# Decay by ScalarE's softplus, gate as exp(-softplus(-x)), and the decay projection at the iteration's end, in a recurrent attention layer on 8 cores

## The chip, the cores and the metric

The kernel runs on the 8 cores of one Trainium2 chip, all with the same program. Each core works on one quarter of one of two sequences: it computes the whole recurrence up to its quarter (shorter histories are padded with zeros in front) and gives out 128 rows. The metric is the device time in microseconds of the slowest core. TensorE, VectorE, ScalarE, GpSimd and SyncE are called PE, DVE, ACT, POOL and SP in the profile.

## What is computed

For each of 16 heads (D = 128) over 512 positions, in float32:

```python
q = short_conv(x @ Wq, conv_q_w); k = ...; v = ...     # 4 taps, then silu
g = -exp(A_log) * softplus(x @ Wfa @ Wfb + dt_bias)    # decay, per channel
beta = sigmoid(x @ Wb)
# scan over t:  S = S * exp(g_t); u = (v_t - k_t S) * beta_t; S = S + k_t u; o_t = q_t S
o = rmsnorm(o, o_norm_w) * sigmoid(x @ Wga @ Wgb)      # the gate
out = x + (o @ Wo) * silu(moe(x))                      # x normalized ahead of all this
```

The scan is computed in chunks of 128 positions, with the triangular inverse built up over seven levels. The experts of `moe` (64 of them, two pairs per head's iteration) ride along in the same loop.

## The kernel before

Every engine has its own program, written out in order by hand, with semaphores between them: `after(engine, step, u)` waits until `step` of head `u` is done, and each engine runs its instructions strictly in the order of its list. All lists share one loop, `for i in range(HEADS + 4)`, and each head passes through it as a pipeline four deep: projections and convolutions of head i, silu, norms and decay of head i-1, levels and inverse of head i-2, and the chain through the four chunks (`solve`, `copy_u`, `grow`, `state`, `old`, `right`) of head i-3. One pass of the loop is called an iteration.

The steps that matter here:

- `project_g` (TensorE, L316) computes the decay's projection into the PSUM bank FB0. The same bank serves in turn the expert matrices `expert_gate_up` (L573, in two halves 0 and 1), `norm_k` (L352), `turn_k`, `turn_half`. `abs_z`, `relu_z` (ScalarE, L996, L1002) read it; `exp_z`, `square_z`, `log_z`, `small_z` (ScalarE) and `poly_z`, `select_z`, `decay_z` (VectorE, L688, L700, L706) make from it the decay's exponent `lz`; `exp_g` (ScalarE, L1031) gives E, the decay. `copy_e`, `decay_k`, `decay_q` on VectorE and `keys`, `total` on GpSimd read E.
- `silus` (ScalarE, L1053 to L1077) is a block: silu of the expert half `sg`, of `act_k`, `act_q`, `act_v`, the sigmoid of `gate`, and then a table load. ScalarE's functions lie in table sets; a load (ACT_TABLE_LOAD) brings one in. In the trace there are three loads per iteration, all in this block: ahead of the first silu (L1062), ahead of the sigmoid (L1076), and the one for logarithm and exponential at its end (L1077).
- `copy_w` l (L1110) copies what `inv_w` l (TensorE, L444, L449) computes, for `inv_t` l (L470, L475). `copy_u` c (L1126) copies what `solve` c (L527) computes; `grow` c (L540) needs it, then `state` c on VectorE, `old` c+1 (L510), `right` c+1 on VectorE, `solve` c+1.
- `level` l (L409, L412) is TensorE's product for level l; `level` 1 (L398) waits for VectorE's `fold` (L823 to L827), which stands near the end of a chain: `norm_k`, `log_k`, `rsqrt_k` (L1086), `unit_k` (L739), `decay_k`, `pair` on GpSimd, `level` 0, `fold`.

TensorE's order at the head of an iteration is `gate_up` half 0, `inv_w` 6, `level` 2, `inv_t` 6, `gate_up` half 1, `out_project`, `inv_w` 2, `solve` 0, `level` 3, `grow` 0, `inv_t` 2, `project_v` half 0, `expert_down`, `old` 1 and so on; `project_g` stands in the middle, between `inv_w` 4 and `grow` 2, and `norm_k` ahead of it.

Of the kernel before, what the change touches and what calls it, by code (L numbers as in the profile page):

```python
# [14 lines left out]
P = 128  # L15
# [19 lines left out]
SMALL = 2.0 ** -7  # L35
# [6 lines left out]
def build(nc, x_in, wproj, wout, wab, wrouter, wshared, wsh_down, wgu, wdown, consts_in, masks,  # L42
          beta_dram, route_dram, out):
    with ExitStack() as ctx:
# [15 lines left out]
        eps, lscale, ln_eps, one, poly_bias, small_bound = [consts[:, BI + n:BI + n + 1] for n in range(6)]  # L60
# [6 lines left out]
        exp_a_dt = sb("exp_a_dt", P, HEADS)  # L67
# [19 lines left out]
        relz, ez, lz, hz = [ring(n, 2, SEQ) for n in ("relz", "ez", "lz", "hz")]  # L87
        small = ring("small", 2, SEQ)
# [13 lines left out]
        def Pt(u):  # L102
# [23 lines left out]
        steps = """project_g abs_z relu_z exp_z log_z square_z small_z poly_z select_z decay_z exp_g copy_e  # L126
# [3 lines left out]
            gate_copy gate_sigmoid expert_gate expert_up expert_silu expert_hidden expert_weigh expert_down  # L130
# [177 lines left out]
        def _(pe):  # L308
            mm = pe.matmul

            def project_g(u):

                loaded(pe, d_wp, u)

                after(pe, "log_k", u - 1)
                mm(FB[0][:, :], weight(u, 6), fa[:, :], start=True, stop=True).then_inc(done["project_g"], 1)  # L316
# [247 lines left out]
            def expert_gate_up(u, g):  # L564
                if g == 0:
                    loaded(pe, d_gu, u)

                    after(pe, "copy_half", u - 2)
                    after(pe, "abs_z", u)
                    after(pe, "relu_z", u)  # L570
                for a in range(PPU):
                    for k in range(KT):
                        m = mm(FB[0][:, (g * PPU + a) * TAIL:(g * PPU + a + 1) * TAIL], gu[:, u % 2, a, k, g, :],  # L573
                               xT[:, k, T0:SEQ], start=k == 0, stop=k == KT - 1)
                m.then_inc(done[("expert_gate", "expert_up")[g]], 1)
# [52 lines left out]
            for i in range(HEADS + 4):  # L628

                if i == 1:  # L630
                    finish_prologue()
                if i == 2:

                    pe.wait_ge(pro_a, PA_ROUTE)
                    pe.wait_ge(pro_v, PV_END)
                run(expert_gate_up, i - 1, 0)
                run(inv_w, i - 3, 6)
                run(level, i - 2, 2)
                run(inv_t, i - 3, 6)
                run(expert_gate_up, i - 1, 1)  # L640
                run(out_project, i - 4)
                run(inv_w, i - 2, 2)
                run(solve, i - 3, 0)
                run(level, i - 2, 3)
                run(grow, i - 3, 0)
                run(inv_t, i - 2, 2)
                run(project_v, i, 0)
                run(expert_down, i - 2)
                run(old, i - 3, 1)
                run(level, i - 2, 4)  # L650
                run(solve, i - 3, 1)
# [24 lines left out]
                run(level, i - 1, 1)  # L676
                run(turn_half, i - 2)
                run(project_q, i)
                run(out_norm, i - 3)

        @block.vector
        def _(ve):
            stt, ts, tt = ve.scalar_tensor_tensor, ve.tensor_scalar, ve.tensor_tensor

            def poly_z(u):

                after(ve, "square_z", u)
                stt(hz(u), hz(u), 13.0 / 16, ez(u), ALU.add, ALU.mult).then_inc(done["poly_z"], 1)  # L688
# [6 lines left out]

            def select_z(u):
                after(ve, "poly_z", u)
                after(ve, "small_z", u)
                after(ve, "log_z", u)
                ve.copy_predicated(lz(u), small(u).bitcast(U32), hz(u)).then_inc(done["select_z"], 1)  # L700

            def decay_z(u):

                after(ve, "select_z", u)
                after(ve, "relu_z", u)
                stt(lz(u), lz(u), neg_exp_a[:, u:u + 1], relz(u), ALU.mult, ALU.subtract)\  # L706
                    .then_inc(done["decay_z"], 1)
# [189 lines left out]
            ts(neg_exp_a[:, :], exp_a[:, :], -1.0, None, ALU.mult)  # L897
            tt(exp_a_dt[:, :], exp_a[:, :], dt_bias, ALU.mult).then_inc(pro_v, 1)
# [13 lines left out]
            for i in range(HEADS + 4):  # L912
# [76 lines left out]
        def _(ac):  # L989
            A = ac.activation  # L990
            LOGEXP = "natural_log_exp_and_others"

            def abs_z(u):
                after(ac, "project_g", u)
                after(ac, "select_z", u - 2)
                A(ez(u), FB[0][:, :], ACT.Abs, bias=dt_bias[:, u:u + 1]).then_inc(done["abs_z"], 1)  # L996

            def relu_z(u):

                after(ac, "project_g", u)  # L1000
                after(ac, "decay_z", u - 2)
                A(relz(u), FB[0][:, :], ACT.Relu, bias=exp_a_dt[:, u:u + 1], scale=exp_a[:, u:u + 1])\  # L1002
                    .then_inc(done["relu_z"], 1)

            def exp_z(u):
                after(ac, "abs_z", u)
                A(ez(u), ez(u), ACT.Exp, scale=-1.0).then_inc(done["exp_z"], 1)

            def log_z(u):
                after(ac, "exp_z", u)  # L1010
                after(ac, "exp_g", u - 2)
                A(lz(u), ez(u), ACT.Ln, bias=one).then_inc(done["log_z"], 1)

            def square_z(u):

                after(ac, "exp_z", u)
                after(ac, "select_z", u - 2)
                A(hz(u), ez(u), ACT.Square, bias=poly_bias, scale=3.0 ** -0.5).then_inc(done["square_z"], 1)

            def small_z(u):  # L1020

                after(ac, "exp_z", u)
                after(ac, "select_z", u - 2)
                A(small(u), ez(u), ACT.Relu, scale=-1.0, bias=small_bound).then_inc(done["small_z"], 1)

            def exp_g(u):
                after(ac, "decay_z", u)
# [3 lines left out]
                A(E(u)[:, 0:SEQ], lz(u), ACT.Exp).then_inc(done["exp_g"], 1)  # L1031
# [21 lines left out]
            def silus(u):  # L1053

                if u == 0:
# [106 lines left out]
            for i in range(HEADS + 4):  # L1162
                run(copy_w, i - 3, 6)
                run(out_rsqrt, i - 4)
                run(square_z, i - 1)
                run(log_z, i - 1)
                run(small_z, i - 1)
                run(copy_w, i - 2, 2)
                run(copy_u, i - 3, 0)
                run(silus, i - 1)  # L1170
                run(copy_u, i - 3, 1)
                run(copy_w, i - 2, 3)
                run(tap_v, i)
                run(exp_g, i - 1)
# [6 lines left out]
                run(abs_z, i)  # L1181
                run(relu_z, i)
# [200 lines left out]
```

## Time and profile before

| | us |
|---|---|
| median of 3 runs | 537.97 |
| lowest, highest | 534.12, 538.01 |
| span of the profiled execution, slowest core (core 3) | 536.2 |
| span of the other cores | 522.3 to 533.4 |

The page gives the span of each core's instructions in one profiled execution and no further time of that execution; the runs' times are those of other executions. The mean granted clock of core 3 is 0.938 of the full one, that of core 0 0.965. In the steady part, from about 112 us to 510 us on core 3, each iteration is a repetition of the last. Before it lies the ramp (normalisation, shared projections, routing, and iterations 0 to 2, in which the pipeline fills), behind it the iterations 16 to 19, in which it runs empty. A row of a timeline gives start, duration, engine, line, operation, and in brackets the idle time of the engine before it and what ended that; a duration can overlap the next instruction's start, so spacing is read from starts.

### The profile page before, as it was taken

To read this page: it belongs to the slowest core of one execution; us is meant where nothing else is said; L and a number is where in the kernel's file an instruction comes from. 1 tells how busy PE (TensorE), PEld (TensorE's weight loads), DVE (VectorE), ACT (ScalarE), POOL (GpSimd) and SP (SyncE) were. 2 spreads that over 40 slices of the span, in tenths; PEclk is the share of its full clock that TensorE was granted. 3 is DMA by queue.
4 is the path that set the end of the run, shared out by engine and by line. 5 is a ranking of instruction groups with operands and counts; after the bars stand their busy time and mean duration, and the time that the engine had idled before them with its cause. 6 is when DMAs were issued, how large, how long until landed. Compare 5 with 4: busy or idle time off the path is not lost.

```text
span 536.2 us, 11798 instructions; the slowest of 8 cores (522.3 to 536.2 us)
## 1 busy us (share of the span) xinstructions
PE 484.3 (90%) x3797; PEld 381.4 (71%) x3797; DVE 418.8 (78%) x1002; ACT 308.6 (58%) x626; POOL 232.0 (43%) x382
## 2 busy tenths in 40 slices
PE   0786599999999999999999999999999999988974
PEld 0442476977878787868796968787878778776842
DVE  2452669379797979797979798989899897978521
ACT  2157264465858485757575766667675848572122
POOL 4203336136363636353536273645455454637200
PEclk9987688589999999999999999999999999999965
DMA  7304930310404040303040312212030401000000
GB/s 216 113 0 84 252 122 2 81 39 2 128 2 129 2 129 2 130 1 129 2 112 19 83 47 47 84 26 106 7 124 2 149 21 31 2 11 1 12 1 10
DMA packets 17291, 32.97 MB, mean 61 GB/s; under 512 B 1472, under 2 KB 8640, under 8 KB 17104
## 3 DMA queue, kind: packets, MB, share of 16 engines
q1 hardware_dynamic: 17232, 32.22, 21.2%
q8 instruction: 32, 0.52, 0.4%
q14 instruction: 27, 0.22, 0.1%
HBM read 32.02 MB, written 0.20 MB: 60 GB/s over the span
## 4 chain that ended last, share of the span: by engine, by line
PE 45%; DVE 32%; issue 14%; ACT 6%; DMA 1%; POOL 1%; DVEq 1%; POOLq 0%; ACTq 0%
PE FB L573 7%; PE LV L409 6%; DVE KpQ L772 4%; PE LV L398 3%; PE IA L470 3%; DVE KpQ L753 3%; PE IA L444 3%; PE FB L332 3%; DVE act_v L722 3%; PE ACC L581 2%; PE FB L343 2%; PE IA L449 2%; PE IA L475 2%; DVE Tt L810 2%; DVE kn L739 2%
## 5 line engine op out<-in xcount | busy, mean ns | idle before, releaser
L1241 POOL TENSOR_TENSOR Ks<-Ks,tot 128x256 f32<-128x256 f32 x96 | 68.7, 715 | 197.1 <-PE LV L409 138.2
L1110 ACT ACTIVATE W<-IA 128x256 f32<-128x256 f32 x80 | 30.6, 383 | 102.9 <-PE IA L449 61.4
L782 DVE COPY_PREDICATED Bt<-mask,LV 128x256 f32<-128x256 uint32 x80 | 34.4, 430 | 41.0 <-PE LV L409 41.0
L409 PE MATMUL LV<-KpQ,Ks 128*128 128x64 f32 (+1 forms) x384 | 54.9, 288 | 0.0
L470 PE MATMUL IA<-Tt,W 128*128 128x64 f32 x384 | 49.9, 274 | 1.3 <-ACT W L1110 1.2
L409 PEld LDWEIGHTS LV<-KpQ,Ks 128*128 128x128 f32 x384 | 49.3, 200 | 1.1
L444 PEld LDWEIGHTS IA<-T,Bt 128*128 128x128 f32 x384 | 48.7, 195 | 1.4 <-issue 0.6
L470 PEld LDWEIGHTS IA<-Tt,W 128*128 128x128 f32 x384 | 47.6, 195 | 3.0 <-ACT W L1110 3.0
L444 PE MATMUL IA<-T,Bt 128*128 128x64 f32 x384 | 49.2, 272 | 0.1
L772 DVE TENSOR_TENSOR KpQ<-KpQ,tot 128x320 f32<-128x320 f32 x96 | 48.1, 502 | 0.0
L573 PE MATMUL FB<-xT,gu 128*128 128x128 f32 x256 | 40.3, 308 | 4.5 <-issue 4.5
L573 PEld LDWEIGHTS FB<-xT,gu 128*128 128x128 f32 x256 | 35.7, 216 | 6.0 <-issue 5.1
L810 DVE COPY_PREDICATED Tt<-mask,IA 128x256 f32<-128x256 uint32 x80 | 34.8, 434 | 5.2 <-PE IA L470 3.1
L722 DVE SCALAR_TENSOR_TENSOR act_v<-FB,wpc,act_v 128x511 f32<-128x511 f32 (+2 forms) x48 | 35.4, 736 | 1.1 <-ACT act_v L1041 1.0
L714 DVE SCALAR_TENSOR_TENSOR act_k<-FB,wpc,act_k 128x511 f32<-128x511 f32 (+2 forms) x48 | 35.4, 737 | 0.2 <-ACT act_k L1036 0.2
L323 PE MATMUL FB<-xT,wpc 128*128 128x512 f32 x64 | 35.4, 645 | 0.0
L332 PE MATMUL FB<-xT,wpc 128*128 128x512 f32 x64 | 35.1, 636 | 0.0
L1228 POOL TENSOR_TENSOR tot<-tot 128x160 f32<-128x160 f32 (+2 forms) x96 | 33.7, 352 | 2.5
L839 DVE STREAM_TRANSPOSE T<-Tt 128x512 f32<-128x512 f32 x48 | 33.9, 705 | 0.6
L1218 POOL TENSOR_TENSOR Ks<-kn,bb 128x512 f32<-128x512 f32 x16 | 22.2, 1388 | 28.0 <-DVE kn L739 19.7
L1126 ACT ACTIVATE U<-CHB 128x128 f32<-128x128 f32 x64 | 17.5, 273 | 22.2 <-PE CHB L527 21.5
L540 PEld LDWEIGHTS CHB<-U,ksT 128*128 128x128 f32 x96 | 16.4, 201 | 17.5 <-ACT U L1126 10.7
(176 smaller groups left out, 1202.7 us busy)
## 6 DMA issues: line engine op xcount, KB each, us to landing
wpc<-wproj SPq DMA_DIRECT2D x16, 518.0 KB, 4.8
gu<-wgu SPq DMA_DIRECT2D x16, 512.0 KB, 6.5
dw<-wdown SPq DMA_DIRECT2D x16, 256.0 KB, 5.3
bb<-beta_rows SPq DMA_DIRECT2D x16, 256.0 KB, 5.5
wbc<-route_rows SPq DMA_DIRECT2D x2, 1024.0 KB, 12.6
wo<-wout SPq DMA_DIRECT2D x16, 128.0 KB, 6.2
mask<-masks SPq DMA_DIRECT2D x1, 1120.0 KB, 12.0
xw<-x SPq DMA_DIRECT2D x1, 512.0 KB, 6.9
```

The lines of the kernel that those rows point to most:

```text
L323: m = mm(FB[1][:, :], weight(u, 2 + k), xT[:, k, :], start=k == 0, stop=k == KT - 1)
L332: m = mm(FB[2][:, :], weight(u, 4 + k), xT[:, k, :], start=k == 0, stop=k == KT - 1)
L409: m = mm(to, chunk(Ks(u), c), q, start=True, stop=True)
L444: m = mm(split(bank_w[:, c * HALF:(c + 1) * HALF], s), chunk(Bt(u, l), c), first(chunk(T(u), c), s), start=True, stop=True)
L470: m = mm(split(bank_t[:, c * HALF:(c + 1) * HALF], s), chunk(W(u), c), second(chunk(Tt(u), c), s), start=True, stop=True)
L573: m = mm(FB[0][:, (g * PPU + a) * TAIL:(g * PPU + a + 1) * TAIL], gu[:, u % 2, a, k, g, :], xT[:, k, T0:SEQ], start=k == 0, stop=k == KT - 1)
L714: stt(act_k(u)[:, j:SEQ], FB[1][:, 0:SEQ - j], tap_of(u, 1, TAPS - 1 - j), act_k(u)[:, j:SEQ], ALU.mult, ALU.add).then_inc(done[f"conv_k{j ...
L722: stt(act_v(u)[:, j:SEQ], FB[2][:, 0:SEQ - j], tap_of(u, 2, TAPS - 1 - j), act_v(u)[:, j:SEQ], ALU.mult, ALU.add).then_inc(done[f"conv_v{j ...
L772: tt(q, q, by.to_broadcast([P, (EXT - lo) // (2 * s), s]), ALU.mult).then_inc(done[f"queries{l}"], 1)
L782: ve.copy_predicated(second(Bt(u, l), s), split(mask[:, l, 0:SEQ // 2].bitcast(U32), s), split(bank[:, 0:SEQ // 2], s))
L810: ve.copy_predicated(second(Tt(u), s), split(mask[:, l, 0:SEQ // 2].bitcast(U32), s), split(src, s))\
L1241: tt(k, k, by.to_broadcast([P, hi // (2 * s), s]), ALU.mult).then_inc(done[f"keys{l}"], 1)
```

## The change

The decay's softplus is computed by one ScalarE instruction, `plus_z`, straight from FB0, and `exp_g` takes the factor -exp(A_log) as its scale. The six ScalarE and three VectorE instructions of the old way go. The gate is exp(-softplus(-x)): `gate_plus` and `gate_exp` instead of the sigmoid. `gate_plus` stands beside `plus_z`, `gate_exp` behind `rsqrt_k`. Table loads are now placed by hand: softplus ahead of `plus_z`, silu ahead of `silus`, logarithm and exponential at the block's end; three per iteration.

The order changes too. ScalarE: `plus_z` and `gate_plus` of head i-1 run at the start of iteration i behind `copy_w` 6; `silus` moves from behind `copy_u` 0 to ahead of it; `exp_g` moves ahead of `tap_v`; `out_rsqrt` moves to the end of the iteration before. TensorE: `project_g` moves to the end of the iteration; `gate_up` half 0 moves behind `inv_t` 6 and `out_project` and waits for `plus_z` of its own iteration; half 1 moves behind `inv_w` 2.

```diff
@@ TensorE, project_g
                 after(pe, "log_k", u - 1)
+                after(pe, "copy_half", u - 2)
                 mm(FB[0][:, :], weight(u, 6), fa[:, :], start=True, stop=True).then_inc(done["project_g"], 1)
@@ TensorE, expert_gate_up
-                    after(pe, "copy_half", u - 2)
-                    after(pe, "abs_z", u)
-                    after(pe, "relu_z", u)
+                    after(pe, "plus_z", u)
@@ TensorE, order in the loop
-                run(expert_gate_up, i - 1, 0)
                 run(inv_w, i - 3, 6)
                 run(level, i - 2, 2)
                 run(inv_t, i - 3, 6)
+                run(out_project, i - 4)
+                run(expert_gate_up, i - 1, 0)
+                run(inv_w, i - 2, 2)
                 run(expert_gate_up, i - 1, 1)
-                run(out_project, i - 4)
-                run(inv_w, i - 2, 2)
                 run(solve, i - 3, 0)
                 run(level, i - 2, 3)
                 run(grow, i - 3, 0)
...
                 run(inv_w, i - 2, 4)
-                run(project_g, i)
                 run(grow, i - 3, 2)
...
                 run(out_norm, i - 3)
+                run(project_g, i)
@@ VectorE, order in the loop
-                run(poly_z, i - 1)
-                run(select_z, i - 1)
-                run(decay_z, i - 1)
@@ ScalarE
+            def plus_z(u):
                 after(ac, "project_g", u)
...
+                A(lz(u), FB[0][:, :], ACT.Softplus, bias=dt_bias[:, u:u + 1]).then_inc(done["plus_z"], 1)
+
+            def gate_plus(u):
+                after(ac, "gate_copy", u)
+                A(gate(u), gate(u), ACT.Softplus, scale=-1.0).then_inc(done["gate_plus"], 1)
+
+            def gate_exp(u):
+                after(ac, "gate_plus", u)
+                A(gate(u), gate(u), ACT.Exp, scale=-1.0).then_inc(done["gate_exp"], 1)
...
+                A(E(u)[:, 0:SEQ], lz(u), ACT.Exp, scale=neg_exp_a[:, u:u + 1]).then_inc(done["exp_g"], 1)
...
             def silus(u):
 
+                ac.preload_act_table_set(SILU)
...
-                after(ac, "gate_copy", u)
...
-                A(gate(u), gate(u), ACT.Sigmoid).then_inc(done["gate_sigmoid"], 1)
                 ac.preload_act_table_set(LOGEXP)
@@ ScalarE, order in the loop
                 run(copy_w, i - 3, 6)
-                run(out_rsqrt, i - 4)
-                run(square_z, i - 1)
-                run(log_z, i - 1)
-                run(small_z, i - 1)
+                if 0 <= i - 1 < HEADS:
+                    ac.preload_act_table_set(SOFTPLUS)
+                run(plus_z, i - 1)
+                run(gate_plus, i - 1)
                 run(copy_w, i - 2, 2)
+                run(silus, i - 1)
                 run(copy_u, i - 3, 0)
-                run(silus, i - 1)
                 run(copy_u, i - 3, 1)
                 run(copy_w, i - 2, 3)
+                run(exp_g, i - 1)
                 run(tap_v, i)
-                run(exp_g, i - 1)
...
                 run(copy_w, i - 2, 4)
-                run(abs_z, i)
-                run(relu_z, i)
+                run(gate_exp, i - 1)
...
-                run(exp_z, i)
                 run(gate_copy, i)
                 run(out_log, i - 3)
+                run(out_rsqrt, i - 3)
                 run(tap_q, i)
```

## Rows read from the trace of the kernel before

**Rows 1.** The page: its header and the engines' busy us and shares.

```profile
span 536.2 us, 11798 instructions; the slowest of 8 cores (522.3 to 536.2 us)
PE 484.3 (90%) x3797; PEld 381.4 (71%) x3797; DVE 418.8 (78%) x1002; ACT 308.6 (58%) x626; POOL 232.0 (43%) x382
```

**Rows 2.** Windows of core 3, sum over five steady stretches, one iteration each.

```profile
sum 139.70, PE 138.51 PEld 111.25 DVE 125.77 ACT 93.54 POOL 70.08; mean PE 27.70 PEld 22.25 DVE 25.15 ACT 18.71 POOL 14.02
```

**Rows 3.** Timeline of TensorE, core 3: three idle times, in the brackets.

```profile
65.20 2.05 PE L573 MATMUL FB<-xT,gu 128*128 128x128 f32 x8 [4.46 <-issue]
...
90.33 1.33 PE L398 MATMUL LV<-Qf,Kf 128*128 128x64 f32 x8 [1.23 <-DVE Qf L827]
...
267.00 0.43 PE L398 MATMUL LV<-Qf,Kf 128*128 128x64 f32 x2 [0.23 <-DVE Qf L827]
```

**Rows 4.** Chain of waits of core 3, TensorE's part: start us, us, what.

```profile
269.76 0.89 PE FB L573 x8
...
271.26 1.09 PE LV L409 x8
272.35 0.60 PE IA L475 x8
...
274.04 0.43 PE ACC L562 x2
...
275.31 0.28 PE CHB L527 x2
275.59 0.89 PE LV L409 x8
...
277.54 0.91 PE FB L332 x2
```

**Rows 5.** Timeline of ScalarE, core 3: start us, us, engine, line, op.

```profile
275.35 0.38 ACT L1110 ACTIVATE W<-IA 128x256 f32<-128x256 f32 x1 [1.64 <-PE IA L444]
275.63 0.27 ACT L1126 ACTIVATE U<-CHB 128x128 f32<-128x128 f32 x1
275.92 1.28 ACT L1062 ACT_TABLE_LOAD   x1
277.21 0.38 ACT L1062 ACTIVATE sg<-FB 128x256 f32<-128x256 f32 x1
...
278.85 1.28 ACT L1076 ACT_TABLE_LOAD   x1
```

**Rows 6.** Timeline of core 3, iteration 16, ScalarE and TensorE.

```profile
477.52 0.28 ACT L1126 ACTIVATE U<-CHB 128x128 f32<-128x128 f32 x1
...
477.94 0.46 PE L540 MATMUL CHB<-U,ksT 128*128 128x128 f32 x2 [1.55 <-ACT U L1126]
```

**Rows 7.** Groups by line, ScalarE: the abs, count, busy, mean ns.

```profile
L996 ACT ACTIVATE ez<-FB,const_sb 128x512 f32<-128x512 f32 x16 | 11.0, 687 | 9.2 <-PE FB L316 9.2
```

**Rows 8.** Timeline of VectorE, core 3: the first decay instruction and the one behind them.

```profile
251.83 0.68 DVE L688 SCALAR_TENSOR_TENSOR hz<-hz,ez 128x512 f32<-128x512 f32 x1
...
254.20 0.41 DVE L864 TENSOR_TENSOR sg<-sg,FB 128x256 f32<-128x256 f32 x1
```

**Rows 9.** Timeline of core 3 behind the key norm, ScalarE and VectorE.

```profile
257.70 0.63 ACT L1086 ACTIVATE rn_k<-rn_k 128x512 f32<-128x512 f32 x1
...
258.59 0.68 DVE L739 TENSOR_TENSOR kn<-act_k,rn_k 128x512 f32<-128x512 f32 x1
```

**Rows 10.** Windows of core 0, iteration 16 (granted clock behind the busy times).

```profile
461.70:465.10 3.40, 1.85 (x17) 1.75 (x17) 2.87 (x7) 2.99 (x6) 3.23 (x5) 1.00 0.01 2
465.20:468.50 3.30, 3.30 (x21) 1.80 (x21) 1.99 (x7) 0.99 (x3) 0.00 (x0) 0.50 0.00 0
```

**Rows 11.** Core 3 behind the idle at 90.33: window, then two starts of L996.

```profile
91.10:111.50 20.40, 20.40 (x92) 18.03 (x91) 9.00 (x23) 10.08 (x18) 3.92 (x7) 0.50 0.27 78
...
82.96 0.69 ACT L996 ACTIVATE ez<-FB,const_sb 128x512 f32<-128x512 f32 x1 [0.53 <-PE FB L316]
...
119.69 0.69 ACT L996 ACTIVATE ez<-FB,const_sb 128x512 f32<-128x512 f32 x1 [0.53 <-PE FB L316]
```

More of the change, by code:

```diff
@@ L34 @@
 NORM_EPS, LN_EPS = 1e-6, 1e-5
-SMALL = 2.0 ** -7
 NEG_BIG = -3.0e38
@@ L59, in build @@
         BI = (NC + 1) * P
-        eps, lscale, ln_eps, one, poly_bias, small_bound = [consts[:, BI + n:BI + n + 1] for n in range(6)]
+        eps, lscale, ln_eps = [consts[:, BI + n:BI + n + 1] for n in range(3)]
         dt_bias = consts[:, BI + 8:BI + 8 + HEADS]
@@ L66, in build @@
         neg_exp_a = sb("neg_exp_a", P, HEADS)
-        exp_a_dt = sb("exp_a_dt", P, HEADS)
         xw = sb("xw", P, NC, HID)
@@ L85, in ring @@
             return lambda u: t[:, u % n, :]
-        relz, ez, lz, hz = [ring(n, 2, SEQ) for n in ("relz", "ez", "lz", "hz")]
-        small = ring("small", 2, SEQ)
+        lz = ring("lz", 2, SEQ)
         E = ring("E", 2, EXT)
@@ L123, in build @@
         acc_f, acc_s = ACC[:, 0:HID], ACC[:, HID:2 * HID]
-        steps = """project_g abs_z relu_z exp_z log_z square_z small_z poly_z select_z decay_z exp_g copy_e
+        steps = """project_g plus_z exp_g copy_e
             project_k tap_k silu_k square_k norm_k log_k rsqrt_k unit_k beta_k decay_k
@@ L129, in build @@
             project_q tap_q silu_q square_q norm_q log_q rsqrt_q unit_q decay_q
-            gate_copy gate_sigmoid expert_gate expert_up expert_silu expert_hidden expert_weigh expert_down
+            gate_copy gate_plus gate_exp expert_gate expert_up expert_silu expert_hidden expert_weigh expert_down
             inv_first diag_p turn_k copy_k
@@ L489, in turn_k @@
                 after(pe, f"keys{LEV}", u)
-                after(pe, "abs_z", u + 2)
-                after(pe, "relu_z", u + 2)
                 after(pe, "log_k", u + 1)
@@ L683, in _ @@
             stt, ts, tt = ve.scalar_tensor_tensor, ve.tensor_scalar, ve.tensor_tensor
-            def poly_z(u):
-                after(ve, "square_z", u)
-                stt(hz(u), hz(u), 13.0 / 16, ez(u), ALU.add, ALU.mult).then_inc(done["poly_z"], 1)
             def copy_e(u):
@@ L694, in copy_e @@
                 ve.tensor_copy(E(u)[:, SEQ:EXT], E(u)[:, T0:SEQ]).then_inc(done["copy_e"], 1)
[L696 to L707, printed above, removed]
             def conv_k(u, j):
@@ L867, in out_gate @@
                 after(ve, "out_square", u)
-                after(ve, "gate_sigmoid", u)
+                after(ve, "gate_exp", u)
                 after(ve, "out_scale", u - 1)
@@ L896, in _ @@
             ve.wait_ge(pro_a, PA_EXPA)
-            ts(neg_exp_a[:, :], exp_a[:, :], -1.0, None, ALU.mult)
-            tt(exp_a_dt[:, :], exp_a[:, :], dt_bias, ALU.mult).then_inc(pro_v, 1)
+            ts(neg_exp_a[:, :], exp_a[:, :], -1.0, None, ALU.mult).then_inc(pro_v, 1)
             ve.wait_ge(pro_p, 5)
@@ L990, in _ @@
             A = ac.activation
-            LOGEXP = "natural_log_exp_and_others"
-            def abs_z(u):
+            LOGEXP, SILU, SIGMOID, SOFTPLUS = "natural_log_exp_and_others", "silu_and_others", "sigmoid_and_others", "softplus"
+            def plus_z(u):
                 after(ac, "project_g", u)
[L995 to L1010, printed above, removed]
-                after(ac, "exp_g", u - 2)
[L1012 to L1024, printed above, removed]
+                after(ac, "exp_g", u - 2)
+                A(lz(u), FB[0][:, :], ACT.Softplus, bias=dt_bias[:, u:u + 1]).then_inc(done["plus_z"], 1)
[5 more added lines that the diff above has]
+                A(gate(u), gate(u), ACT.Exp, scale=-1.0).then_inc(done["gate_exp"], 1)
             def exp_g(u):
-                after(ac, "decay_z", u)
+                after(ac, "plus_z", u)
+                if u == 0:
+                    ac.wait_ge(pro_v, PV_LOGITS - 1)
                 after(ac, "queries1", u - 2)
@@ L1030, in exp_g @@
                 after(ac, "total1", u - 2)
-                A(E(u)[:, 0:SEQ], lz(u), ACT.Exp).then_inc(done["exp_g"], 1)
+                A(E(u)[:, 0:SEQ], lz(u), ACT.Exp, scale=neg_exp_a[:, u:u + 1]).then_inc(done["exp_g"], 1)
             def tap_k(u):
@@ L1073, in silus @@
                     A(route_t, CHB[0:EXPERTS, P:P + TAIL], ACT.Copy).then_inc(pro_a, 1)
+                    ac.preload_act_table_set(SIGMOID)
                     A(beta_sb, IA[0:HEADS, :], ACT.Sigmoid).then_inc(pro_a, 1)
                     A(shg, shared_gate, ACT.Sigmoid).then_inc(pro_a, 1)
-                A(gate(u), gate(u), ACT.Sigmoid).then_inc(done["gate_sigmoid"], 1)
                 ac.preload_act_table_set(LOGEXP)
@@ L1189, in _ @@
                 run(copy_half, i - 2)
-                run(exp_z, i)
                 run(gate_copy, i)
                 run(out_log, i - 3)
+                run(out_rsqrt, i - 3)
                 run(tap_q, i)
+            ac.preload_act_table_set(SILU)
             ac.wait_ge(end_v, 1)
@@ L1341 @@
     at = (NC + 1) * P
-    consts[:, at:at + 6] = [NORM_EPS, -0.5 * np.log(D), LN_EPS, 1.0, -0.25 * 3.0 ** 0.5, SMALL]
+    consts[:, at:at + 3] = [NORM_EPS, -0.5 * np.log(D), LN_EPS]
     consts[:, at + 8:at + 8 + HEADS] = g["dt_bias"].reshape(HEADS, D).T
```

## The prediction

> **What bounds the kernel now.** I read the page first, then the windows of the steady part, the chain of waits through one iteration, the timelines of ScalarE and VectorE beside it, and last the granted clock around the few places where TensorE really stands idle.
>
> The page's busy shares [rows 1] put TensorE at 90% of the span and VectorE at 78%. In the steady part it is tighter. Five iterations in a row, each cut at the same place of the program, take 139.70 us, 27.94 each, and TensorE is busy for 138.51 of them, 27.70 each [rows 2]. So its own work fills all but some 0.25 us of a head's period. The one steady gap is 0.23 us before L398 (`level` 1), which waits for VectorE's `fold` [rows 3]. A faster VectorE or ScalarE can therefore give back 0.2 to 0.3 us per head, while each new wait of TensorE costs its full length. The question is what order of work the change makes on ScalarE, and whether what TensorE waits for still comes in time.
>
> **Part 1: `copy_u` 0 goes behind the table block (new wait of TensorE).** ScalarE executes in order. Before, its order was `copy_w` 2, `copy_u` 0, then `silus`. After, `silus` stands between `copy_w` 2 and `copy_u` 0. TensorE's order around it is `inv_w` 2, `gate_up` 1, `solve` 0, `level` 3, `grow` 0, and `grow` 0 waits for `copy_u` 0. `copy_w` 2 can't run before `inv_w` 2 has ended, so everything counts from that end, E.
> ScalarE, from the steady rows [rows 5]: `copy_w` 2 starts 0.04 us after E (275.31 to 275.35) and lasts 0.38; a table load follows a finished instruction by 0.02, so it starts at E+0.44; the silu of `sg` follows the load's start by 1.29, at E+1.73; from that silu's start to the start of the next load are 1.64 us (277.21 to 278.85), at E+3.37; that load takes 1.29, so `copy_u` 0 starts at E+4.66 and ends at E+4.94 (0.28). From a U copy's end to TensorE's next start are 0.14 us [rows 6] (477.80 to 477.94). `grow` 0 starts at E+5.08.
> TensorE between E and `grow` 0: `gate_up` 1 0.89 (the price of the first half, after full-size tiles), `solve` 0 0.28, `level` 3 0.89, together 2.06 [rows 4]. Stall: 5.08 - 2.06 = 3.0 us per head. The sigmoid's load that the change removes here is already left out (it and its ACTIVATE stood behind the silus).
> Behind `grow` 0 in TensorE's queue stand `inv_t` 2, `project_v`, `expert_down`, `old` 1, and `state` 0 on VectorE waits for it with `queries` 4 behind; all of these only move with it, as nothing later in the head was waited for by less.
> The trace already shows this wait once. In the iteration where no `project_v` is left to cover the block, L540 stands idle for 1.55 us behind the same block, there for `copy_u` 1 [rows 6]. It happens in 14 iterations after the change (`grow` 0 of heads 0 to 13, those that have a `silus`): 14 x 3.0 = 42.0 us. In that last one, the old 1.5 us stall is given back: -1.5.
>
> By the Trainium skill, "ScalarE: Activation LUTs", section "What ACT_TABLE_LOAD costs", a switch costs some 1.38 us of drain beyond the load itself; by that the two loads ahead of `copy_u` 0 would make the stall 3.0 + 2.8 = 5.8 us and the sum 39 us longer. This trace disagrees: the next instruction starts 1.29 us after a load's start, and the load 0.02 us after the end of the last one [rows 5].
>
> **Part 2: `gate_up` 0 now waits for a softplus that has only just been started.** `project_g` moves to the iteration's end, `plus_z` runs at the start of the next, behind `copy_w` 6 and a table load; `gate_up` 0 needs FB0 free. From the end of `inv_w` 6: W copy after 0.04, with 0.38, load after 0.02 with 1.29, the softplus priced as the abs that read the same bank, L996 (0.69 us [rows 7]), 0.14 to TensorE: 2.56. TensorE has `level` 2 1.09, `inv_t` 6 0.60, `out_project` 0.43 in that time, 2.12 [rows 4]. Stall 0.44; I take 0.4, since `out_project` now follows a small-tile group and may be 0.2 longer. 14 x 0.4 = 5.6 us. A softplus isn't in the trace: from below, the cheapest 512-column ACTIVATE (about 0.6, no change), from above twice the abs, which makes the stall 1.1 and adds 9.7 us. It's one ACTIVATE, so I take the abs. `gate_plus` and `gate_exp` (0.3 each, priced as the U copy of the same width [rows 5]) lie in ScalarE's idle time (58% busy, [rows 1]) ahead of `inv_w` 2 and behind `rsqrt_k`.
>
> **Part 3: less work on VectorE, and a cover taken away.** `poly_z`, `select_z`, `decay_z` take 2.37 us of VectorE per head (251.83 to 254.20, [rows 8]). But they end before the point that sets `fold`: `unit_k` (L739, 258.59) waits for `rsqrt_k` (L1086), which ended at 258.33 and hangs on TensorE's `norm_k` [rows 9]. So `unit_k` gains 0.2 us at most, and the VectorE work from there to `fold` stays, up to L398 at 267.00 [rows 3]. At the same time `project_g` (0.91 us, priced as the equally wide half of `project_v`, L332 [rows 4]) leaves TensorE's queue between `norm_k` and L398; it was the cover. TensorE reaches L398, and the `inv_t` 4 and `old` 3 before it, 0.91 us earlier, and finds them ready 0.2 us earlier: 0.7 us more idle time there, and the 0.91 is done at the end instead. 13 x 0.7 = 9.1 us (iterations 3 to 15). Bounds: 0 if VectorE's freed time did carry through, 0.91 if nothing of it does.
> ScalarE loses abs, relu, exp, square, ln and the small relu, six passes of 512 columns at about the abs's 0.69 us [rows 7], some 4.2 us per head, nearly all in its idle time; it isn't the bound, so this is nothing by itself. No DMA moves; no SP queue is passed.
>
> **Part 4: the ramp.** In iteration 2, L573 stood idle 4.46 us [rows 3], with no compute engine to wait for, so I take it to be its weights; `level` 2 (1.09 at the full clock [rows 4], about 1.7 at the half clock of that stretch) now goes ahead of it: -1.7. The block that follows there loses the sigmoid switch, and the L398 behind it loses its 1.23 us idle [rows 3]: -1.2. Together -2.9.
>
> **Sum at unchanged clock:** 536.2 + 42.0 - 1.5 + 5.6 + 9.1 - 2.9 = 588.5 us, a period of 27.94 + 3.0 + 0.4 + 0.7 = 32.0 us.
>
> **Part 5: the clock.** Idle time of TensorE costs a second time. On core 0, the same 1.5 us idle of iteration 16 falls into 461.7 to 465.1; in the next 3.3 us the granted clock is 0.50 (1.2 GHz), then full again (2.4 GHz) [rows 10]. Read in the same way, six of the eight cores show this; cores 2 and 3 do not. The price: after the 1.23 us idle before L398 at 90.33, core 3 stayed at 0.50 for 20.4 us, and that head took 36.73 us (82.96 to 119.69) instead of 27.94: 8.8 us [rows 3, 11]. That is 0.43 us for each us at the low level. Four cores fell there, two of them for so long. The short fall of core 0 costs by it 3.3 x 0.43 = 1.4 us. A 3.0 us idle is twice as long as the one that did it in six cores of eight, so I take one short fall at each: 14 x 1.4 = 20 us. From below 0, from above 8.8 each. What follows `grow` 0 are the large `project_v` and `expert_down`; the long fall on core 3 ended while those ran, so the short one is nearer.
> The Trainium skill, "TensorE: Matmul & The Clock Gate", section "HAM oscillation", tells of a kernel in which every pass pays such a fall again because of one wait per pass; it speaks against this change, and the row of core 0 agrees for a single wait.
>
> 588.5 + 20 = 608.5. The profiled span lies 1.8 us below the median of the runs (537.97), and I carry that over: **610 us**.
>
> **Rivals.**
> - The forecast, stall and a short fall at each head: 600 to 625 us. Chance 0.42.
> - The clock stays low for long after the stalls. At twice the short price 610 + 20 = 630, at the long price each time 590 + 14 x 8.8 = 713. For it: core 3's 20.4 us. Against it: the dense work behind the stall. 0.28, most of it below 650.
> - The clock stays up, as on cores 2 and 3 in iteration 16: 588.5 + 1.8 = 590, and 581 if core 3's old fall in the ramp is also gone. 0.20.
> - Not slower: the block before `copy_u` 0 is short enough that `grow` 0 doesn't wait. Then the 0.23 us per head goes too, with 2.9 of the ramp and perhaps the old fall: 538 - 3.2 - 2.9 = 532, or 523. It decides at 2.06 us from E; the rows make it 5.08, and without both loads still 2.5. For it speaks only that 2.37 us on VectorE and 4.2 us on ScalarE are really gone. 0.07.
> - The softplus is much dearer than one pass, or the hand-placed loads don't do what they say: 620 to 640. 0.03.
>
> **How the numbers follow.** The forecast is 610. The range 578 to 650 takes the forecast, the unchanged clock and the nearer part of the long falls: 0.42 + 0.20 + about 0.19. Within 1% (what a measurement here can tell from no change) and faster share the fourth rival: faster 0.05, within 1% 0.03, slower 0.92.
>
> **What would show it.** Right: L540 idle about 3 us before `grow` 0 in every head, released by the U copy; L573 idle 0.4 us, released by the softplus; L398's idle near 1 us; periods of 32 us, or 33 to 34 with a clock row below 1.00; the SILU and LOGEXP loads between the W and the U copy. Wrong: a U copy ahead of the SILU load, a steady period below 28 us, or PEclk at 9 throughout beside a time above 600 (then another wait is at work).

## The result, and the profile after

The changed kernel takes 619.49 us (median of 4 runs, 617.57 to 620.37), the kernel before 537.99 us in the same comparison: 1.152 times as long (interval 1.147 to 1.158). The forecast was 610 us, range 578 to 650. In some executions the cores of one die show a lower granted clock and the time is some per cent longer; the ratios and intervals below leave these out, and runs over 1.5% above the fastest of their kernel, and the medians don't.

The page of the changed kernel (header, busy us and shares, granted clock in tenths per slice):

```profile
span 618.3 us, 11568 instructions; the slowest of 8 cores (608.1 to 618.3 us)
PE 516.5 (84%) x3797; PEld 395.7 (64%) x3797; DVE 386.3 (62%) x953; ACT 268.4 (43%) x563; POOL 215.1 (35%) x382
PEclk9995797999989898989999898989899898988675
```

Against [rows 1] every engine has a smaller share of a longer span, and VectorE and ScalarE also have less to do: 386.3 us for 418.8, 268.4 for 308.6. What grew is idle time, and TensorE's own busy time (516.5 for 484.3 us, with the same 3797 instructions), since part of it now runs at a lower clock: the 9s of the clock row are mixed with 8s through the whole steady part.

TensorE in one steady iteration, core 4 (timeline; in brackets the idle time before, and what ended it). Lines have shifted: L396 is the old L398, L447 the old L449, L473 the old L475, L558 the old L562, L567 the old L573, L536 the old L540, L410 the old L412, L442 the old L444, L468 the old L470, L330 the old L332, L523 the old L527; L314 is `project_g`:

```profile
464.93 1.10 PE L396 MATMUL LV<-Qf,Kf 128*128 128x64 f32 x8 [0.54 <-DVE Qf L803]
...
467.52 1.02 PE L314 MATMUL FB<-fa,wpc 128*128 128x512 f32 x2
468.48 0.68 PE L447 MATMUL IA<-T,Bt 64*64 64x64 f32 x8
469.08 1.16 PE L407 MATMUL LV<-KpQ,Ks 128*128 128x64 f32 x8
470.17 0.67 PE L473 MATMUL IA<-Tt,W 64*64 64x64 f32 x8
470.78 0.70 PE L558 MATMUL ACC<-wo,osc 128*128 128x256 f32 x2
471.72 1.13 PE L567 MATMUL FB<-xT,gu 128*128 128x128 f32 x8 [0.24 <-ACT lz L968]
...
473.52 1.11 PE L567 MATMUL FB<-xT,gu 128*128 128x128 f32 x8
474.47 0.39 PE L523 MATMUL CHB<-vT,Tt 128*128 128x128 f32 x2
...
478.77 0.46 PE L536 MATMUL CHB<-U,ksT 128*128 128x128 f32 x2 [3.02 <-ACT U L1080]
479.07 1.66 PE L468 MATMUL IA<-Tt,W 128*128 128x64 f32 x8
480.52 2.02 PE L330 MATMUL FB<-xT,wpc 128*128 128x512 f32 x2
...
499.06 1.10 PE L396 MATMUL LV<-Qf,Kf 128*128 128x64 f32 x8 [0.54 <-DVE Qf L803]
```

Three waits stand there: 0.54 us before L396 (it was 0.23, [rows 3]), 0.24 before L567, 3.02 before L536. From L396 to L396 it is 34.13 us; on all eight cores the steady periods lie between 34.13 and 34.22 with few exceptions. Behind L536, `inv_t` 2 takes 1.66 us where it takes 1.00 later in the same iteration, and the half of `project_v` 2.02 where the other half takes 1.08.

ScalarE over the wait (timeline):

```profile
473.73 0.38 ACT L1064 ACTIVATE W<-IA 128x256 f32<-128x256 f32 x1 [1.95 <-PE IA L442]
474.13 1.28 ACT L1009 ACT_TABLE_LOAD   x1
475.42 0.38 ACT L1017 ACTIVATE sg<-FB 128x256 f32<-128x256 f32 x1
...
477.06 1.28 ACT L1031 ACT_TABLE_LOAD   x1
478.35 0.28 ACT L1080 ACTIVATE U<-CHB 128x128 f32<-128x128 f32 x1
```

Compare [rows 5]: there the U copy stood ahead of the first load. Now it follows both.

The granted clock of core 4 around it (windows; the clock is the third number from the end):

```profile
475.70:479.20 3.50, 0.48 (x5) 0.46 (x5) 0.56 (x2) 2.90 (x6) 0.64 (x1) 1.00 0.97 355
479.20:482.60 3.40, 3.40 (x12) 2.37 (x11) 1.83 (x4) 0.00 (x0) 0.00 (x0) 0.50 0.09 32
482.60:509.80 27.20, 26.31 (x223) 20.54 (x222) 20.83 (x52) 13.21 (x29) 12.12 (x22) 1.00 0.09 25
```

The clock falls to 0.50 (1.2 GHz) as the wait ends, is low for 3.4 us, and then full again. Every one of the eight cores has such a stretch in each steady iteration, nearly always of this one length.

### The profile page after: what moved, and what is told of

The parts are those of the page before. It is cut to its first block, busy times and chain, and to the rows that moved or that the text cites. A ratio compares the mean times of both kernels' runs of the same rounds, so it can differ in the third digit from the quotient of the medians.

```text
span 618.3 us, 11568 instructions; the slowest of 8 cores (608.1 to 618.3 us)
## 1 busy us (share of the span) xinstructions
PE 516.5 (84%) x3797; PEld 395.7 (64%) x3797; DVE 386.3 (62%) x953; ACT 268.4 (43%) x563; POOL 215.1 (35%) x382
## 4 chain that ended last, share of the span: by engine, by line
PE 48%; DVE 20%; ACT 15%; issue 10%; DMA 3%; SPq 2%; DVEq 1%; POOL 0%; ACTq 0%; POOLq 0%
PE FB L330 6%; PE IA L468 6%; PE FB L567 6%; PE IA L442 5%; PE LV L407 4%; ACT L1031 3%; PE ACC L575 3%; DVE KpQ L748 3%; ACT L1119 3%; PE LV L396 3%; DVE act_v L698 2%; PE FB L314 2%; DVE KpQ L729 2%; PE CHB L536 2%; ACT L1009 2%
## 5 line engine op out<-in xcount | busy, mean ns | idle before, releaser
L1195 POOL TENSOR_TENSOR Ks<-Ks,tot 128x256 f32<-128x256 f32 x96 | 61.0, 636 | 296.0 <-PE LV L407 223.3
L468 PE MATMUL IA<-Tt,W 128*128 128x64 f32 x384 | 58.7, 305 | 2.7 <-ACT W L1064 1.4
L468 PEld LDWEIGHTS IA<-Tt,W 128*128 128x128 f32 x384 | 55.2, 221 | 6.1 <-ACT W L1064 6.0
L536 PE MATMUL CHB<-U,ksT 128*128 128x128 f32 x96 | 22.1, 314 | 43.5 <-ACT U L1080 43.3
L536 PEld LDWEIGHTS CHB<-U,ksT 128*128 128x128 f32 x96 | 16.2, 199 | 54.3 <-ACT U L1080 46.4
L442 PE MATMUL IA<-T,Bt 128*128 128x64 f32 x384 | 50.7, 278 | 0.1
L442 PEld LDWEIGHTS IA<-T,Bt 128*128 128x128 f32 x384 | 49.4, 201 | 0.6 <-issue 0.4
L748 DVE TENSOR_TENSOR KpQ<-KpQ,tot 128x320 f32<-128x320 f32 x96 | 46.6, 486 | 0.0
L330 PE MATMUL FB<-xT,wpc 128*128 128x512 f32 x64 | 45.4, 804 | 0.0
L567 PE MATMUL FB<-xT,gu 128*128 128x128 f32 x256 | 38.8, 299 | 6.6 <-DMA gu<-wgu 3.4
L567 PEld LDWEIGHTS FB<-xT,gu 128*128 128x128 f32 x256 | 33.9, 207 | 12.1 <-issue 8.3
L321 PE MATMUL FB<-xT,wpc 128*128 128x512 f32 x64 | 34.4, 627 | 3.0 <-ACT rn_q L1045 3.0
L1182 POOL TENSOR_TENSOR tot<-tot 128x160 f32<-128x160 f32 (+2 forms) x96 | 31.2, 325 | 2.5
```

The lines of the kernel that those rows point to most:

```text
L330: m = mm(FB[2][:, :], weight(u, 4 + k), xT[:, k, :], start=k == 0, stop=k == KT - 1)
L442: m = mm(split(bank_w[:, c * HALF:(c + 1) * HALF], s), chunk(Bt(u, l), c), first(chunk(T(u), c), s), start=True, stop=True)
L468: m = mm(split(bank_t[:, c * HALF:(c + 1) * HALF], s), chunk(W(u), c), second(chunk(Tt(u), c), s), start=True, stop=True)
L536: mm(ch_s, chunk(ksT(u), c), U(2 * u + c % 2), start=True, stop=True).then_inc(done[f"grow{c}"], 1)
L748: tt(q, q, by.to_broadcast([P, (EXT - lo) // (2 * s), s]), ALU.mult).then_inc(done[f"queries{l}"], 1)
L1195: tt(k, k, by.to_broadcast([P, hi // (2 * s), s]), ALU.mult).then_inc(done[f"keys{l}"], 1)
```

## The experiments

Each was compared with the kernel before on the same chip. "Filled" means that matmuls whose result is never read are put into an idle time of TensorE.

**e1: the copy ahead of the block.** The changed kernel with one line of ScalarE's order put back.

```diff
 run(copy_w, i - 2, 2)
-run(silus, i - 1)
 run(copy_u, i - 3, 0)
+run(silus, i - 1)
```

> The changed kernel with one line of ScalarE's order put back: copy_u 0 ahead of the silu block. Theory (the wait of grow 0 for that copy, and the clock that falls behind it, are what costs): L536 no longer idles before grow 0, the granted clock stays at 1.00 in the steady part, and a period is 27.94 + 0.24 (gate_up 0 behind the softplus) + 0.7 (cover of project_g gone) + some 0.1 = 29.0 us instead of 34.15; the time falls by 14 x 5.15 = 72 us to about 547 us. Still slower than before by 1.5 to 2%. Rival (the order of gate_up and project_g on TensorE, or the softplus itself, is the main cost): the time stays above 590 us.

Measured: 549.45 us (before: 537.34). This is the median of four runs, 543.94 and 545.44 us, and 553.47 and 553.61; by the first two it is 75 us less than the changed kernel, by the median of all 70. Timeline of TensorE and the window of one iteration, core 1:

```profile
353.60 1.10 PE L396 MATMUL LV<-Qf,Kf 128*128 128x64 f32 x8 [0.54 <-DVE Qf L803]
...
360.39 1.13 PE L567 MATMUL FB<-xT,gu 128*128 128x128 f32 x8 [0.24 <-ACT lz L968]
...
364.26 0.39 PE L536 MATMUL CHB<-U,ksT 128*128 128x128 f32 x2
331.30:360.50 29.20, 28.32 (x236) 22.19 (x237) 23.03 (x59) 16.13 (x34) 12.74 (x23) 1.00 0.20 60
```

L536 at 364.26 has no idle time before it, the clock is 1.00, and the period is 29.2 us. The theory stands, and the rival (above 590 us) falls. The remaining 1.25 us per period over [rows 2] belong to the other two moves.

**e2: the wait kept, but filled.** The changed kernel with three matmuls of 128x512 ahead of `grow` 0.

```diff
 run(level, i - 2, 3)
+if 3 <= i <= HEADS:
+    after(pe, "conv_k3", i - 1)
+    for _ in range(3):
+        mm(FB[1][:, :], ones, ident4, start=True, stop=True)
 run(grow, i - 3, 0)
```

> The changed kernel with three matmuls of 128x512 put into TensorE's wait ahead of grow 0, in each of the 14 iterations; their result is never read. They take 3 x 0.91 = 2.7 of the 2.99 us of idle time, so the wait stays, but TensorE isn't idle in it. Theory (the clock falls because TensorE idles, and costs 1.7 to 1.9 us per period): granted clock 1.00 behind grow 0, inv_t 2 back from 1.50 to 0.84 us and the half of project_v from 1.81 to 0.91, a period of 32.2 us, and with more work on TensorE the time is shorter, 593 us (590 to 598). Rival (the clock falls for something else, or costs nothing where TensorE waits anyway): 617 to 625 us.

Measured: 591.38 us, 1.101 times before (1.096 to 1.107), 28 us less than the changed kernel with 42 matmuls more. Timeline of TensorE, and the window behind the wait, core 0:

```profile
360.55 2.74 PE L642 MATMUL FB<-const_sb 128*128 128x512 f32 x6
363.73 0.46 PE L536 MATMUL CHB<-U,ksT 128*128 128x128 f32 x2 [0.44 <-ACT U L1084]
364.02 1.00 PE L468 MATMUL IA<-Tt,W 128*128 128x64 f32 x8
364.86 1.08 PE L330 MATMUL FB<-xT,wpc 128*128 128x512 f32 x2
363.70:367.10 3.40, 3.37 (x21) 2.82 (x22) 1.86 (x5) 0.00 (x0) 0.00 (x0) 1.00 0.25 95
```

L536 still can't start before the U copy, but TensorE idles 0.44 us instead of 3.02, the clock stays at 1.00, `inv_t` 2 takes 1.00 us and the half of `project_v` 1.08. The period is 32.46 us instead of 34.15: the fall costs 1.7 us per period. That is the clock's price measured by itself.

**e3: the same move alone, on the kernel before.** Its block holds three loads, so the wait should be longer by the sigmoid's part.

```diff
 run(copy_w, i - 2, 2)
-run(copy_u, i - 3, 0)
 run(silus, i - 1)
+run(copy_u, i - 3, 0)
```

> The kernel before, with only ScalarE's copy_u 0 moved behind its silu block, which there still holds the sigmoid and three loads. Theory: from the end of inv_w 2 the copy's result is ready after 0.44 + 1.29 + 1.64 + 1.29 + 0.33 + 1.29 + 0.28 + 0.14 = 6.7 us, TensorE has 1.17 us of work until grow 0, so it waits 5.5 us per head, and the clock falls behind it: 538 + 14 x 5.5 + 14 x 1.8 - 1.5 = 639 us (620 to 660). Rival (the wait matters only together with the other moves of the change): 538 to 560 us.

Measured: 650.94 us, 1.213 times before (1.204 to 1.222). The wait, and two iterations' windows, core 1:

```profile
364.60 0.77 PE L540 MATMUL CHB<-U,ksT 128*128 128x128 f32 x2 [5.53 <-ACT U L1126]
320.00:357.00 37.00, 31.16 (x247) 25.04 (x246) 26.67 (x65) 19.55 (x40) 14.03 (x24) 0.91 0.14 48
357.00:393.60 36.60, 30.77 (x238) 24.44 (x237) 25.35 (x63) 18.93 (x38) 14.01 (x23) 0.91 0.15 48
```

The wait is 5.53 us, the working gave 5.5. The move alone slows the old kernel by more than the whole change does. The period varies: 36.97, 35.67 and 36.59 us from L398 to L398 from 313.9 us on, 36.4 in the mean. The clock is at 0.91 over a period, with low stretches of 6.8 and 10.2 us in changing order, so what is left for it and for the stop itself is 3.0 us per period (36.4 less 27.9 and 5.5) and not the 1.8 expected; over 14 periods that is more than the 12 us by which the expectation missed.

**e4: a new cover for `project_g`'s old place.** e1, and `expert_down` moved between `inv_w` 4 and `grow` 2.

```diff
 run(project_v, i, 0)
-run(expert_down, i - 2)
...
 run(inv_w, i - 2, 4)
+run(expert_down, i - 2)
 run(grow, i - 3, 2)
```

> The kernel of e1, and in TensorE's order expert_down (0.86 us) moved from behind project_v's first half to where project_g stood before the change, between inv_w 4 and grow 2. Theory (project_g was the cover of the stretch from norm_k to level 1, and moving it to the end costs 0.7 us per period): the idle time before L396 falls from about 0.55 to 0.2 us or less, a period is 28.3 us, and the time is 9 us below e1, about 538 us. Rival (a cover there is worth nothing): the time of e1 within 2 us.

Measured: 544.97 us (542.21 to 547.66), 1.017 times before (1.010 to 1.025). That is no less than the 543.94 and 545.44 us of e1's shorter runs: the 9 us do not show in the time, and by the time alone the rival stands. Timeline and window, core 2:

```profile
344.14 1.10 PE L396 MATMUL LV<-Qf,Kf 128*128 128x64 f32 x8 [0.22 <-DVE Qf L803]
344.10:372.50 28.40, 27.90 (x235) 22.07 (x235) 23.04 (x59) 16.17 (x35) 12.77 (x23) 1.00 0.19 62
```

The idle before L396 is back at 0.22 us and the period 28.36 us, 0.84 less than in e1, on all eight cores: the cover's worth, by a move that takes no work away. The metric is the slowest core, and in the profiled execution cores 1 and 2 (540.6 and 541.0 us) fell to half clock for 23.9 us more behind L396 of iteration 16; the other six stand at 524.4 to 533.0 us, against 538.6 to 543.7 for e1's eight. The falls come up again below.

**e5: the loads earlier.** e4, with the softplus load ahead of `copy_w` 6 and the silu load ahead of `copy_w` 2.

```diff
+if 0 <= i - 1 < HEADS:
+    ac.preload_act_table_set(SOFTPLUS)
 run(copy_w, i - 3, 6)
-if 0 <= i - 1 < HEADS:
-    ac.preload_act_table_set(SOFTPLUS)
...
+if 0 <= i - 1 < HEADS:
+    ac.preload_act_table_set(SILU)
 run(copy_w, i - 2, 2)
```

> The kernel of e4, with the loads of the softplus and silu tables each moved ahead of the W copy that stands before them, so that ScalarE loads while it would wait for TensorE. Theory (the 0.21 us that gate_up 0 waits for the softplus is its table load, and TensorE pays another 0.2 us to start again after it): no idle before L567, a period of 27.95 us for 28.36, and 5 us less than e4, about 540 us, within 1% of before. Rival (the period is set elsewhere): 28.3 us and the time of e4.

Measured: 541.08 us, 1.005 times before (1.002 to 1.009). The period is 28.21 us, not 27.95. Timelines of ScalarE and TensorE, core 0:

```profile
344.01 1.28 ACT L1117 ACT_TABLE_LOAD   x1
345.30 0.38 ACT L1063 ACTIVATE W<-IA 128x256 f32<-128x256 f32 x1
...
345.83 0.35 PE L473 MATMUL IA<-Tt,W 64*64 64x64 f32 x3 [0.29 <-ACT W L1063]
```

The wait before L567 is gone, but the load now ends too late for the W copy, and `inv_t` 6 (L473) waits 0.29 us for it. The first half of the theory holds, the 0.26 us more were not to be had this way.

**e6: VectorE's decay work left out.** The kernel before without `poly_z`, `select_z`, `decay_z`; `exp_g` reads `log_z`'s result.

```diff
-run(poly_z, i - 1)
-run(select_z, i - 1)
-run(decay_z, i - 1)
```

> The kernel before, without VectorE's three instructions of the decay (poly_z, select_z, decay_z are left out; exp_g reads log_z's result with scale -1, so the decay is another function). Nothing is moved. Theory (they are not on the path, TensorE's own work and the chain behind rsqrt_k are): the idle before L398 falls from 0.23 us to 0 to 0.1, a period from 27.94 to 27.75 us, the time by 3 us. Rival (VectorE, 90% busy in the steady part, is the bound and gives back much of the 2.37 us per period): a period of 26 to 27 us and 15 to 25 us less.

Measured: 533.75 us in one execution, against a median of 538.55. The trace is clearer than the time. Window of one iteration, and L398, core 5:

```profile
319.00:346.90 27.90, 27.69 (x235) 22.24 (x235) 23.05 (x59) 18.65 (x39) 12.75 (x23) 1.00 0.20 63
346.91 0.32 PE L398 MATMUL LV<-Qf,Kf 128*128 128x64 f32 x1 [0.22 <-DVE Qf L827]
```

VectorE is busy for 23.05 us of the period instead of 25.15 [rows 2], and the period is 27.94 us and the wait before L398 0.22 us, as before. The rival (VectorE is the bound) falls, and of the theory the 0.2 us that it still gave to VectorE's freed time. The 4.8 us less in one time are within what the runs of the kernel before span (533.42 to 539.88).

**e7 and e8: the ramp filled.** e5, and the kernel before, each with 10 matmuls of 128x512 in TensorE's waits in iterations 1 and 2 (e8 one more in iteration 16). The small ones (10 of them, the expectation counts one too many) stood one iteration too late, behind the last chain and not in it, so these two runs tell of the ramp alone. `fill(bank, n, cols)` issues n matmuls of 128 x cols into a bank that is free; of the ramp's edits e8's two largest:

```diff
+if i == 1:
+    fill(LV[1], 4)
 run(project_g, i)
...
+if i == 2:
+    pe.wait_ge(pro_a, PA_BETA)
+    fill(IA, 4)
 run(expert_gate_up, i - 1, 0)
```

> The kernel of e5, and matmuls whose result isn't read put into TensorE's idle time in the ramp (iterations 1 and 2: 10 of 128x512) and between the steps of the last head's chain (11 of 128x192). Theory (the clock falls by idle time, and the two ends, some 25 us each at half clock, pay for it): shorter low stretches at both ends, each us spared worth 0.43 us; 10 us less than e5, about 530 us, and less spread from core to core. Rival (the added matmuls take their own time there, or the clock falls anyway): the time of e5 or up to 8 us more.

> The kernel before with the same kind of matmuls at both ends (iterations 1 and 2, one in iteration 16 ahead of grow 1, 11 in the last head's chain). Theory as for e7: about 527 us for 537. Rival: 537 us or more. Against e7 it shows whether the change's own part, with its waits mended, is worth anything.

Measured: e8 530.09 us, 0.985 times before (0.977 to 0.992); e7 539.78 us, 1.003 times (0.999 to 1.007). e8 came within 3 us of the expected, though that counted on the small matmuls too. e7 did not gain on e5's 541.08: its expectation of 530 us missed, and the rival's number came. Its L396 of iteration 16 and its windows from there on, core 0:

```profile
477.19 0.55 PE L396 MATMUL LV<-Qf,Kf 128*128 128x64 f32 x3 [0.76 <-DVE Qf L834]
...
479.00:484.00 5.00, 4.90 (x29) 4.10 (x29) 3.52 (x9) 1.33 (x4) 2.96 (x6) 0.61 0.00 0
484.00:504.00 20.00, 19.97 (x101) 18.88 (x99) 6.29 (x18) 1.98 (x6) 2.27 (x5) 0.50 0.03 7
```

Some 3 us behind the 0.76 us wait this core falls to half clock for 24 us, and core 4 for 55 us. The other six have the same wait and don't fall there; their spans are 519 to 526 us against 533.6 and 539.7.

The wait alone doesn't decide it. In the profiled executions of the kernel before, e1, e6 and e8 all eight cores have this wait of 0.75 to 0.79 us before level 1 of iteration 16, and none of the 32 falls within the next 8 us; in those of e4, e5 and e7 8 of 24 fall. What else it takes is not shown.

**e9 and e10: the chain filled as well.** e8 and e7 with the small matmuls in the right iteration, and one of 128x256 ahead of that L396 (L398).

```diff
+if i == HEADS + 2:
+    fill(FB[0], 1, 192)          # ahead of each old, solve, grow and read_out
...
+if i in (2, HEADS):
+    after(pe, "keep6", i - 2)
+    fill(LV[1], 1, 512 if i == 2 else 256)
 run(level, i - 1, 1)
```

> The kernel of e8 with the 11 matmuls of 128x192 moved one iteration forward (i = 18), where the last head's chain runs and TensorE idles 0.43 us at each step; in e8 they stood behind it (i = 19), so e8 tried the ramp alone. And one of 128x256 ahead of level 1 in iteration 16, where TensorE idles 0.77 us. Theory: the low stretch from about 500 us to the end gets shorter, the chain's steps go from 1.24 to 1.0 us or less, 3 to 8 us less than e8, about 525 us. Rival (the added matmuls delay the steps that they stand ahead of): the time of e8 or up to 5 us more.

> The kernel of e7 with the same two edits as e9. In e7 and e5 some cores fall to half clock at about 480 us, behind the 0.77 us idle ahead of level 1 in iteration 16, for 24 to 58 us, others not at all, and that spreads the spans from 519 to 540 us. Theory: with that idle time filled no core falls there, all spans lie near 520 us, and the time is 525 us, level with e9 within 1%. Rival (the fall there has another cause): spans still up to 540 us.

Measured: e9 524.37 us, 0.979 times before (0.968 to 0.991). Three of its four runs lie at 522.42 to 525.06 us, and the fourth at 546.24. In its trace the half clock from about 500 us on lasts 4.5 to 12.5 us, core by core, against 18.2 to 24.2 in the kernel before. Windows of core 3 to the end of its program, before and e9:

```profile
514.30:536.20 21.90, 11.13 (x30) 6.95 (x28) 3.94 (x12) 3.77 (x9) 0.00 (x0) 0.50 0.02 6
500.00:517.30 17.30, 9.70 (x46) 6.01 (x44) 3.75 (x11) 3.73 (x9) 0.00 (x0) 0.83 0.03 9
```

e10 ran 13 times: five runs at 522.40 to 525.63 us, seven at 534.74 to 540.48, one at 587.03. Its ratio, 0.983 (0.974 to 0.993), rests on the five; the median of all is 536.41, against 538.04 for the 13 runs of the kernel before. Spans and clocks of cores of the profiled execution, 522.91 us:

```profile
core 0: 514.9 us, clock 0.991
...
core 5: 521.1 us, clock 0.985
```

Here all eight spans lie between 514.9 and 521.1 us, the wait before L396 of iteration 16 is 0.32 to 0.35 us, and no core falls behind it. But in each of the seven runs at 534.74 to 540.48 us one to three cores, not always of one die, have spans of 529.6 to 538.7 us at a clock of 0.948 to 0.963, as the two cores that fell in e7 (0.952 and 0.940). This is the number of the rival (spans still up to 540 us). No trace of such a run is kept, so where those cores lost their time is open, and that filling this wait prevents the fall is not shown.

So e9 beats the kernel before by some 2%, and its edit is the filling alone. e10 reaches the same time in five runs of 13. The softplus, with its waits mended, is worth nothing that these runs can tell.

## Why the prediction was right

The time was in the range and 9.5 us above the forecast. By its steps:

- **Part 1, the wait of `grow` 0: right in place, releaser and size.** 3.0 us were worked out, 3.02 us is the row, in each steady iteration of all cores. e1 takes it away by one line, e3 makes it 5.5 us by the same arithmetic. Of the 82 us by which the slowest core's span grew, 14 x 3.0 = 42 are this. The Trainium skill, "ScalarE: Activation LUTs", section "What ACT_TABLE_LOAD costs", would have made it 5.8 with its drain; the load at 477.06 is followed by the copy at 478.35, 1.29 us on, and no drain shows.
- **Part 2, `gate_up` 0 behind the softplus: right in size.** L567 starts 2.55 us after the end of `inv_w` 6 (469.17 to 471.72; 2.56 was worked out). TensorE's work ahead of it takes 2.3 us, not 2.12, so only 0.24 us show as idle; `out_project` takes the other 0.2, as the prediction had allowed. Measured by starts over the same groups of work, TensorE lost 5.99 - 5.55 = 0.44 us (468.48 to 474.47 above, and before the rows below), for the 0.4 taken. L567's first group costs nothing more for the wait ahead of it: it takes 1.13 us, in the second half without a wait 1.11. The softplus costs what the abs cost: 688 ns (L968) for 687 [rows 7].

```profile
269.60 1.06 PE L573 MATMUL FB<-xT,gu 128*128 128x128 f32 x8
...
275.15 0.44 PE L527 MATMUL CHB<-vT,Tt 128*128 128x128 f32 x2
```

- **Part 3, the lost cover: right in kind, a little short.** From L536 to the next L396 e1 takes 18.55 us (353.60 + 29.21 - 364.26), before it were 18.64: taking `project_g` (0.91) out of that stretch shortened it by 0.09, not by 0.2. So 0.8 us per period and not 0.7. e4 wins 0.84 back with another cover. The idle before L396 grew by only 0.3 of it. The larger part stands earlier: without the cover `grow` 2 and `inv_t` 4 wait for ScalarE, whose `copy_u` 2 stands in its list behind `log_k` and `rsqrt_k`. From `inv_w` 4 to `level` 6 it is 2.91 us before (first two rows, core 3) and still 2.57 in e1 (the others, core 1), with 0.91 of work taken out. That VectorE's freed time gives nothing fits e6.

```profile
285.58 1.00 PE L444 MATMUL IA<-T,Bt 128*128 128x64 f32 x8
...
288.49 0.78 PE L412 MATMUL LV<-KpQ,Ks 128*64 128x64 f32 x8
...
373.46 1.00 PE L442 MATMUL IA<-T,Bt 128*128 128x64 f32 x8
374.47 0.46 PE L536 MATMUL CHB<-U,ksT 128*128 128x128 f32 x2
...
376.03 0.78 PE L410 MATMUL LV<-KpQ,Ks 128*64 128x64 f32 x8
```

- **Part 4, the ramp: one half came, the other didn't.** On core 3 L567 starts as before at 65.2 us, when its weights land (row below), but 1.6 us of its idle time are filled, and `level` 1 starts at 88.71 us instead of 90.33, 1.6 us earlier: about the -1.7 that was given to the moved `level` 2. The -1.2 for the idle time of L398 [rows 3] did not come: L396 still waits 1.22 us for `fold` there. From core to core this is not clean, since the places of the low clock moved: `level` 1 of iteration 2 starts 3 us earlier in the mean of eight cores, from 7.8 earlier to 4.2 later.

```profile
65.15 2.08 PE L567 MATMUL FB<-xT,gu 128*128 128x128 f32 x8 [2.91 <-DMA gu<-wgu]
...
88.71 1.10 PE L396 MATMUL LV<-Qf,Kf 128*128 128x64 f32 x8 [1.22 <-DVE Qf L803]
```

- **Part 5, the clock: right in kind, too small.** 1.4 us per head were taken from a single 3.3 us stretch, 1.7 were measured (e2). `project_v` and `inv_t` run at full cost in that stretch, and they lose 0.9 and 0.66 us, more than the 0.43 per us taken from a mixed stretch. That makes 4 us over 14 periods.
- **The sum.** 32.0 + 1.4 = 33.4 us per period were forecast, 34.15 measured: +0.3 from the clock, +0.1 from part 3, and some 0.2 us around the long wait that are not part of it (period of e2 less that of e1 and the wait: 32.46 - 29.21 - 3.02). The twelve even periods from `level` 1 of iteration 3 on make 9 us of the miss. The rest came out even by luck, by the slowest core of each profile (core 3 before, core 4 after): the period in which core 3 had stood at half clock for 20.4 us went from 36.86 to 35.77 us instead of growing by 5.5, and from `level` 1 of iteration 16 to the end it takes 52.7 us instead of 46.0, behind a fall of 13.7 us that only cores 0 and 4 have. Neither was in the sum, and -6.6 and +6.6 cancel.

The rival of a clock that stays up falls, and that of long stretches too: one short stretch per head is what the steady part shows on every core. The rival on the other side fell with L536.

## What to carry to other kernels

An in-order engine that serves two consumers should get the short result that another engine waits for out before it starts a block with table loads: measure the distance from the producer's end in the waiter's queue, 2.06 us here, against the time until the result is there, 5.08. A piece of independent work in a queue may be a cover, so before moving it, look at which chain runs beside it. And where TensorE must wait for some us, matmuls that nobody reads can make the program faster (28 us in e2, nothing in e7).

## What was not expected

- The fall behind the 3 us wait is nearly the same every time, on all cores, while in iteration 16, 2 to 3 us behind a wait of 0.77 us, some cores of one and the same program go to half clock for 24 to 58 us (e4, e5, e7) and others not at all, though all have the wait. Such a fall moves a core's span by 7 to 20 us, about what the lost cover costs in the whole program (14 x 0.84 = 12 us), and it hides that gain in the time of e4.
- 22 matmuls more took 2% off the kernel before (e9). The Trainium skill, "TensorE: Matmul & The Clock Gate", section "HAM oscillation", tells of a program that paid for each of its waits in this way; the low stretch of 3.4 us in each period of the changed kernel and the 1.7 us that e2 wins back agree.
- 2.1 us less VectorE work per period, 8% of what it does, changed neither the period nor the one wait for VectorE (e6).
